# Expert stage of a mixture-of-experts layer: groups of 512 rows in a ring of four buffers, in place of groups of 256 rows in a ring of eight

## The chip, the cores and the metric

One core of one Trainium2 chip. The metric is the device time of one launch in microseconds (us), the median of several runs.

## What is computed

Two transformer layers over x of 128 x 64 x 128 numbers (8192 rows of 128, all float32). Each layer adds a gated cross attention over a context, and then a gated feed-forward part. The feed-forward part of layer 0, which the change touches, is a mixture of E = 8 experts, of which each row uses its best two:

```python
probs = softmax(_ln(xf, ...) @ router_w.T + router_b)
topw, topi = jax.lax.top_k(probs, 2); topw = topw / sum(topw)
def expert(ls, lb, W1, B1, W2, B2):                 # 128 -> 512 -> 128
    h = gelu(_ln(xf, ls, lb) @ W1.T + B1)
    return h @ W2.T + B2
out = sum over the two chosen experts of topw * expert(row)
```

Layer 1 then has an attention of 16 heads of 64 and a feed-forward part with quantised weights and a convolution over three neighbours.

## The kernel before

The program has three blocks, one after the other, and each begins only when every engine and every awaited DMA of the one before is done.

1. `layer0`: attention of layer 0, router, and the sorting of rows. Each expert owns a fixed region of XROWS = 8192 rows in a DRAM buffer (`rows_in`), and GpSimd scatters each row, normalised, to its two slots with indirect DMAs (L796). Ahead of that, SP fills `rows_in` and `rows_out` with zeros, in one DMA each (L269, L271). At the end VectorE makes two tables of NGR entries (L764 to L777): `owner`, the expert of group t, and `row_group`, where its rows lie.
2. `expert_groups`: the experts, group by group. A group is W = GE x P = 256 rows of one expert. A region is rounded up to whole groups, and as the counts are known only on the chip, a fixed number of groups is always worked through: NGR = 2T/256 + E - 1 = 71, the worst case.
3. `attention_ffn`: layer 1. It fetches each row's two results from `rows_out` with indirect DMAs (L1616).

In block 2 each engine runs its own loop, written by the helper `pipelined`: at step s an engine does each of its parts for group s minus that part's lag. For TensorE (PE) a step is: `turn` of group s (transposes of the row tiles into the PSUM tile psX, L881), `hidden` of group s-1 (four matmuls with the first weights, into psH, L890), `project` of group s-2 (with the second weights, into psY, L898). ScalarE (ACT) applies gelu to psH and writes hT (L916). VectorE (DVE) takes psX out as xT with `take_x` (L926), and psY out as yg with `take_y` (L932). GpSimd (POOL) stores yg to `rows_out` (L977). SP loads, for each group, the 579 KB of that expert's weights into wx (L867) and the group's rows into xg (L869). Every weight block is loaded again for each group, also where the expert stays the same.

The names that follow come back below. `x_in`, `w_in`: a group's rows, its weights have landed. `y_ready`: take_y of a group is done. `h_ready`: one gelu is done. The ring of wx and xg has XB = 8 buffers: the load of group t waits until take_y of group t-8 is done. psH holds two groups, by the parity of t.

A float32 matmul or transpose of one line of code shows as instructions of its own on the chip: a matmul as two, a transpose as one. So a group is 2 + 8 + 16 = 26 of them.

Of the kernel before, what the change touches and what calls it, by code (L numbers as in the profile page):

```python
# [104 lines left out]
def layer0(nc, a, X, ident, gate, weight, slot, owner, row_group, att, ffn, prep, xs, ys):  # L105

    with ExitStack() as ctx:
# [129 lines left out]
        @block.sync  # L237
        def _(sp):
            xt = a["x"].rearrange("(t p) d -> p t d", p=P)

            def load_x(c):
                lo, hi = NORMS[c]
                sp.dma_start(X[:, lo:hi, :], xt[:, lo:hi, :]).then_inc(x_in[c], 16)

            def load_ctx(c):
                lo, hi = NORMS[c]
                sp.dma_start(ctxT[:, lo * P:hi * P], a["ctxT"][:, lo * P:hi * P]).then_inc(ctx_in[c], 16)

# [20 lines left out]
            sp.dma_start(xs.rearrange("(g p i) d -> p g (i d)", p=P, i=G4),  # L269
                         zero[:].unsqueeze(1).broadcast_to([P, SLOTS // (G4 * P), G4 * D])).then_inc(s["zero_out"], 16)  # L270
            sp.dma_start(ys.rearrange("(g p i) d -> p g (i d)", p=P, i=G4),  # L271
                         zero[:].unsqueeze(1).broadcast_to([P, SLOTS // (G4 * P), G4 * D])).then_inc(s["clear_out"], 16)
# [212 lines left out]
        def _(dve):  # L485
# [277 lines left out]
            per = float(GE * P)  # L763
# [13 lines left out]
            link(vec.scalar_tensor_tensor(row_group[:], ownerf[:], float(XROWS // (GE * P)), startf[:], ALU.mult, ALU.add))  # L777
# [52 lines left out]
def expert_groups(nc, a, ident, gate, owner, row_group, xs, ys, passed, att, ffn, prep):  # L830

    with ExitStack() as ctx:
# [11 lines left out]
        yg = sb("yg", [P, 2, GE, D])  # L844
# [17 lines left out]
        @block.sync  # L862
        def _(sp):
            def load(t, u, z4, w):
# [6 lines left out]
            pipelined(sp, NGR, [(0, load)], turns=8)  # L871

        @block.tensor
        def _(pe):
            mm = nc.tensor.matmul

            def turn(t, u, z4, w):
                wait(pe, x_in[w], 2 * (t - w) + 16)
# [14 lines left out]
            def project(t, u, z4, w):  # L893
                wait(pe, s["h_ready"], FM * (t + 1))
                wait(pe, s["y_ready"], t - 1)
                for i in range(GE):
# [5 lines left out]
            def weight_sums(t, u, z4, w):  # L902
# [4 lines left out]
            pipelined(pe, NGR, [(0, turn), (1, hidden), (1, weight_sums), (2, project)], turns=8)  # L907

        @block.scalar
        def _(act):  # L910
            def gelu(t, u, z4, w):
# [6 lines left out]
            pipelined(act, NGR, [(0, gelu)], turns=8)  # L918

        @block.vector  # L920
        def _(dve):
            def take_x(t, u, z4, w):
                wait(dve, s["x_ps"], t + 1)
                wait(dve, w_in[w], 2 * (t - w) + 16)
                wait(dve, s["h_ps"], 2 * (t - 1))
# [3 lines left out]
            def take_y(t, u, z4, w):  # L929
                wait(dve, s["y_ps"], t + 1)  # L930
                wait(dve, y_out[u], 8 * (t - u))
                nc.vector.tensor_tensor(yg[:, u, :, :], psY[:, u, 0:GE, :],  # L932
                                        wx[:, w, ob2:ob2 + D].unsqueeze(1).broadcast_to([P, GE, D]),
# [9 lines left out]
            def prepare(t, u, z4, w):  # L943
# [25 lines left out]
            pipelined(dve, NGR, [(0, take_x), (2, take_y), (1, prepare)], turns=8)  # L969

        @block.gpsimd
        def _(pool):
            def store(t, u, z4, w):
# [5 lines left out]
            pipelined(pool, NGR, [(0, store)], turns=8)  # L979
# [708 lines left out]
```

## Time and profile before

| | |
|---|---|
| median of 3 runs | 1678.97 us (1674.92 to 1685.63) |
| profiled execution, its own time | 1674.92 us |
| its span, first to last instruction | 1673.2 us |
| block 2 on PE, first transpose to the end of the last project | 447.0 to about 716.1 us |
| granted TensorE clock, mean of the span | 0.959 |

A page's sums of busy time mix the three blocks. To read block 2, take the views over its own stretch of the time. In a view by line, "us" is busy time and the number behind it the mean of one instruction in ns. The pipelined PE instructions overlap in the records, so the pace of PE is read from starts, not from durations.

### The profile page before, as it was taken

What the parts mean: (1) busy time and instruction counts of PE and PEld (TensorE: products, weight loads), DVE (VectorE), ACT (ScalarE), POOL (GpSimd) and SP (SyncE); (2) the same over time, 40 slices, a digit from 0 to 9 for tenths busy, and PEclk for the clock granted to TensorE, in tenths of its full rate; (3) what the DMA queues carried; (4) which work ended last, traced back from release to release, by engine and by line L of the source; (5) the groups of instructions that cost most, each with busy time, mean ns of one, the idle gap of its engine ahead of it and who ended that gap; (6) DMA issues with size and microseconds to landing.
All of it is one profiled execution on the core that took longest, in us unless ns stands there. A gap on an engine that the chain in (4) does not pass through costs nothing.

```text
span 1673.2 us, 51613 instructions
## 1 busy us (share of the span) xinstructions
PE 1511.3 (90%) x20165; PEld 1236.8 (74%) x20165; DVE 1191.6 (71%) x3036; ACT 983.6 (59%) x1983; POOL 711.4 (43%) x605
## 2 busy tenths in 40 slices
PE   5999999998399999948999999999999999999865
PEld 3777777776299999936887777777778777777643
DVE  5788888898232222246789888888888888877865
ACT  3787877873144444415566666666666666666644
POOL 2335666676311111145755544545444453333300
PEclk9999999997599999969999999999999999999976
DMA  9999940011487777510100000000000000000000
GB/s 303 398 386 381 373 165 26 25 35 38 150 252 232 227 227 228 155 41 25 36 23 16 19 21 21 21 21 24 21 21 21 21 21 12 12 12 15 7 9 17
DMA packets 95622, 169.86 MB, mean 102 GB/s; under 512 B 11984, under 2 KB 43728, under 8 KB 95152
## 3 DMA queue, kind: packets, MB, share of 16 engines
q1 hardware_dynamic: 82800, 140.35, 25.6%
q0 software_dynamic: 11600, 26.10, 4.9%
q8 instruction: 153, 2.51, 0.6%
q10 hardware_dynamic: 1008, 0.40, 0.1%
q14 instruction: 61, 0.50, 0.1%
HBM read 75.71 MB, written 91.10 MB: 100 GB/s over the span
## 4 chain that ended last, share of the span: by engine, by line
PE 25%; DVE 12%; issue 9%; ACT 8%; POOL 1%; DMA 1%; ACTq 0%; DVEq 0%; POOLq 0%
PE L1psM L1176 7%; PE L1psY L1127 3%; PE L1psY L1119 3%; PE L1psY L1134 3%; ACT L1PT L1289 2%; DVE L1am L1535 2%; PE L1psS L1145 2%; ACT L1hc L1306 2%; PE L1psT L1168 2%; DVE L1hs L1530 1%; PE L1psF L1201 1%; PE L1psF L1193 1%; PE L1psT L1154 1%; ACT L1OT L1294 1%; ACT L1KT L1268 1%
## 5 line engine op out<-in xcount | busy, mean ns | idle before, releaser
L1606 POOL TENSOR_TENSOR L1sc<-L1sc,L1rden 128x1024 f32<-128x1024 f32 x64 | 139.5, 2179 | 281.8 <-DVE L1rden L1497 281.7
L916 ACT ACTIVATE GhT<-GpsH,Gwx 128x256 f32<-128x256 f32 x284 | 118.6, 470 | 152.1 <-PE GpsH L890 150.7
L790 POOL TENSOR_TENSOR L0sc<-L0sc,L0top 128x1024 f32<-128x1024 f32 x64 | 121.6, 1900 | 150.5 <-DVE L0top L548 150.3
L1318 ACT ACTIVATE L1z<-L1psF,L1nround,L1scl 128x512 f32<-128x512 f32 x51 | 39.6, 777 | 235.6 <-DVE L1scl L1543 235.6
L1601 POOL TENSOR_TENSOR L1sc<-L1sc,L1top 128x1024 f32<-128x1024 f32 x64 | 121.8, 1904 | 131.1 <-DVE L1top L1488 131.0
L932 DVE TENSOR_TENSOR Gyg<-GpsY,Gwx 128x256 f32<-128x256 f32 x71 | 30.2, 425 | 194.5 <-PE GpsY L898 194.5
L1176 PE MATMUL L1psM<-L1WO,L1OT 128*128 128x128 f32 x1024 | 130.8, 282 | 30.3 <-DVE X L1549 30.2
L1127 PEld LDWEIGHTS L1psY<-L1xnT,L1WQ 128*128 128x128 f32 x1024 | 129.4, 193 | 30.7 <-ACT L1xnT L1263 17.1
L1119 PE MATMUL L1psY<-L1cx,L1WK 128*128 128x128 f32 x1024 | 137.3, 278 | 11.9 <-DMA L1cx<-in_ctxT 11.9
L1176 PEld LDWEIGHTS L1psM<-L1WO,L1OT 128*128 128x128 f32 x1024 | 120.6, 193 | 36.1 <-issue 34.8
L1127 PE MATMUL L1psY<-L1xnT,L1WQ 128*128 128x128 f32 x1024 | 143.0, 284 | 0.0
L977 POOL DMA_DIRECT2D rows_out<-Gyg x71 | 38.4, 541 | 242.7 <-issue 242.7
L898 PEld LDWEIGHTS GpsY<-Gwx,GhT 128*128 128x128 f32 x1136 | 137.8, 192 | 3.6
L1616 POOL DMA_INDIRECT L1yr<-rows_out,slot x128 | 123.1, 961 | 39.5 <-issue 24.1
L796 POOL DMA_INDIRECT rows_in<-L0xr,slot x128 | 124.2, 970 | 34.7 <-issue 31.7
L898 PE MATMUL GpsY<-Gwx,GhT 128*128 128x128 f32 x1136 | 138.2, 275 | 0.0
L890 PE MATMUL GpsH<-GxT,Gwx 128*128 128x256 f32 x568 | 135.8, 382 | 0.0
L1119 PEld LDWEIGHTS L1psY<-L1cx,L1WK 128*128 128x128 f32 x1024 | 126.2, 194 | 12.2 <-DMA L1cx<-in_ctxT 12.1
L1134 PE MATMUL L1psY<-L1WV,L1cx 128*64 128x512 f32 x512 | 126.1, 612 | 9.4 <-ACT L1QT L1273 9.4
L1268 ACT ACTIVATE L1KT<-L1psY 128x512 f32<-128x512 f32 x128 | 77.3, 604 | 65.8 <-PE L1psY L1119 64.5
L890 PEld LDWEIGHTS GpsH<-GxT,Gwx 128*128 128x128 f32 x568 | 103.6, 192 | 11.3
L316 PE MATMUL L0psS<-L0KT,L0QT 32*64 32x256 f32 x1024 | 87.4, 410 | 15.0 <-ACT L0V L446 7.7
(248 smaller groups left out, 3749.7 us busy)
## 6 DMA issues: line engine op xcount, KB each, us to landing
Gwx<-in_experts SPq DMA_DIRECT2D x71, 579.0 KB, 4.1
rows_in<-L0zero SPq DMA_DIRECT2D x1, 33792.0 KB, 93.4
rows_out<-L0zero SPq DMA_DIRECT2D x1, 33792.0 KB, 191.2
Gxg<-rows_in SPq DMA_DIRECT2D x71, 128.0 KB, 3.6
rows_out<-Gyg POOLq DMA_DIRECT2D x71, 128.0 KB, 3.9
L1cx<-in_ctxT SPq DMA_DIRECT2D x64, 64.0 KB, 1.9
out<-X SPq DMA_DIRECT2D x64, 64.0 KB, 1.7
L0ctxT<-in_ctxT SPq DMA_DIRECT2D x1, 2560.0 KB, 18.7
```

Source lines behind the costliest of these rows:

```text
L790: nc.gpsimd.tensor_tensor(sc[:, t % 4, :, :], sc[:, t % 4, :, :], top[:, t % 2, :].unsqueeze(2).broadcast_to([P, H, S]), ALU.subtract).the ...
L796: nc.gpsimd.indirect_dma_start(xs, bass.IndirectOffsetOnAxis(ap=slot[:, t, k:k + 1].bitcast(U32), axis=0), xr[:, t % XR, :], None).then_in ...
L890: last = mm(psH[:, u, m, :], wx[:, w, m * P:(m + 1) * P], xT[:, u, :], start=True, stop=True)
L898: last = mm(psY[:, u, i, :], hT[:, u, m, i * P:(i + 1) * P], wx[:, w, o2 + m * D:o2 + (m + 1) * D], start=(m == 0), stop=(m == FM - 1))
L916: nc.scalar.activation(hT[:, u, m, :], psH[:, u, m, :], ACT.Gelu, bias=wx[:, w, ob1 + m:ob1 + m + 1]).then_inc(s["h_ready"], 1)
L1119: last = mm(psY[:, c, i * P:(i + 1) * P], WK[:, j * P:(j + 1) * P], cx[:, t % CR, :], start=True, stop=True)
L1127: last = mm(psY[:, c, i * P:(i + 1) * P], WQ[:, j * P:(j + 1) * P], xnT[:, t % 2, :], start=True, stop=True)
L1134: last = mm(psY[64 * p:64 * p + 64, b, :], cx[:, t % CR, 64 * b:64 * b + 64], rhs, start=True, stop=True)
L1176: last = mm(psM[:, 1, :], OT[:, t % 2, i, :], WO[:, i, :], start=(i == 0), stop=(i == HP - 1))
L1601: nc.gpsimd.tensor_tensor(sc[:, t % SR, :, :], sc[:, t % SR, :, :], broad(top[:, t % 2, :]), ALU.subtract).then_inc(s["shifted"], 1)
L1606: nc.gpsimd.tensor_tensor(sc[:, t % SR, :, :], sc[:, t % SR, :, :], broad(rden[:, t % 2, :]), ALU.mult).then_inc(s["probs_ready"], 1)
L1616: nc.gpsimd.indirect_dma_start(yr[:, t % YR, k, :], None, ys, bass.IndirectOffsetOnAxis(ap=slot[:, t, k:k + 1].bitcast(U32), axis=0)).then ...
```

## The change

The group grows from 256 to 512 rows (GE is gone, G4 = 4 row tiles of 128). NGR becomes 2 x 16 + 7 = 39. The ring of weights and rows shrinks from eight buffers to four: the load of group t waits for take_y of group t-4. psX, xT, hT, yg and psY grow to 512 columns. psH becomes [P, FM, 512], one group in place of two, and its matmul m of group t waits for the gelu m of group t-1; it signals after each matmul, and not after each second one. The buffers in DRAM grow by the new rounding from 132 to 135 zero-filled pieces of 512 rows. The loops are unrolled over four steps, and not eight.

```diff
-GE = 2
-XB = 8
-NGR = 2 * T // (GE * P) + E - 1
+NGR = 2 * NG + E - 1
-XGROUPS = E * XROWS // (GE * P) + E
-SLOTS = XGROUPS * GE * P
+XGROUPS = E * XROWS // (G4 * P) + E - 1
+SLOTS = XGROUPS * G4 * P
...
-            per = float(GE * P)
+            per = float(G4 * P)
...
-        W = GE * P
-        wx = sb("wx", [P, XB, EXW])
-        xg = sb("xg", [P, XB, GE, D])
+        W = G4 * P
+        wx = sb("wx", [P, 4, EXW])
+        xg = sb("xg", [P, 4, G4, D])
...
-        psH = ctx.enter_context(nc.psum_tensor("GpsH", [P, 2, FM, W], F32))
-        psY = ctx.enter_context(nc.psum_tensor("GpsY", [P, 2, 512 // D, D], F32))
+        psH = ctx.enter_context(nc.psum_tensor("GpsH", [P, FM, W], F32))
+        psY = ctx.enter_context(nc.psum_tensor("GpsY", [P, 2, G4, D], F32))
...
-                wait(sp, s["y_ready"], t - XB + 1)
+                wait(sp, s["y_ready"], t - 3)
...
-                for c in range(2):
-                    wait(pe, s["h_ready"], FM * (t - 2) + 2 * c + 2)
-                    for m in (2 * c, 2 * c + 1):
-                        last = mm(psH[:, u, m, :], wx[:, w, m * P:(m + 1) * P], xT[:, u, :], start=True, stop=True)
-                    last.then_inc(s["h_ps"], 1)
+                for m in range(FM):
+                    wait(pe, s["h_ready"], FM * (t - 1) + m + 1)
+                    mm(psH[:, m, :], wx[:, w, m * P:(m + 1) * P], xT[:, u, :], start=True, stop=True).then_inc(s["h_ps"], 1)
...
-                for i in range(GE):
+                for i in range(G4):
                     for m in range(FM):
                         last = mm(psY[:, u, i, :], hT[:, u, m, i * P:(i + 1) * P], wx[:, w, o2 + m * D:o2 + (m + 1) * D],
...
-                    if m % 2 == 0:
-                        wait(act, s["h_ps"], 2 * t + m // 2 + 1)
-                    nc.scalar.activation(hT[:, u, m, :], psH[:, u, m, :], ACT.Gelu,
+                    wait(act, s["h_ps"], FM * t + m + 1)
+                    nc.scalar.activation(hT[:, u, m, :], psH[:, m, :], ACT.Gelu,
```

What TensorE's queue holds for one step in block 2 (turn, hidden, project), before; the step with the rows of group 5 is shown, the bracket is what an instruction waits for:

```order
L881 MATMUL GpsX<-ident,Gxg 128x128 [waits GxT_ready,Gx_in5]
L881 MATMUL GpsX<-ident,Gxg 128x128
L890 MATMUL GpsH<-GxT,Gwx 128x256 [waits Gh_ready,Gw_in4,GxT_ready]
L890 MATMUL GpsH<-GxT,Gwx 128x256
L890 MATMUL GpsH<-GxT,Gwx 128x256 [waits Gh_ready]
L890 MATMUL GpsH<-GxT,Gwx 128x256
L898 MATMUL GpsY<-Gwx,GhT 128x128 [waits Gy_ready,Gh_ready]
L898 MATMUL GpsY<-Gwx,GhT 128x128 x7
```

And of the changed kernel, the step of group 5, whose rows come in buffer 1 of four:

```order
L879 MATMUL GpsX<-ident,Gxg 128x128 [waits GxT_ready,Gx_in1]
L879 MATMUL GpsX<-ident,Gxg 128x128 x3
L887 MATMUL GpsH<-GxT,Gwx 128x512 [waits Gh_ready,Gw_in0,GxT_ready]
L887 MATMUL GpsH<-GxT,Gwx 128x512 [waits Gh_ready] x3
L894 MATMUL GpsY<-Gwx,GhT 128x128 [waits Gy_ready,Gh_ready]
L894 MATMUL GpsY<-Gwx,GhT 128x128 x15
```

The order of the parts within a step is the same. Transposes go from two to four, the hidden matmuls stay four but are twice as wide, and the project matmuls go from 8 to 16.

On SP, the first load that waits, in the changed kernel: four loads stand ahead of it without a wait. Before, eight did.

```order
L865 DMA Gwx<-in_experts 128x1158
L866 TENSOR_LOAD row_group
L866 ISA x2
L867 ISA
L867 DMA Gxg<-rows_in 128x512
L65 UNCONDITIONAL_BRANCH
L65 ISA
L864 ISA [waits Gy_ready]
L864 TENSOR_LOAD owner
L864 ISA x2
L865 ISA
L865 DMA Gwx<-in_experts 128x1158
```

The wait for `y_ready` has moved ahead of the fifth load, and the row DMA is 128x512 in place of 128x256.

## Rows read from the trace of the kernel before

**Rows 1.** The page: busy time of each engine.
```profile
PE 1511.3 (90%) x20165; PEld 1236.8 (74%) x20165; DVE 1191.6 (71%) x3036; ACT 983.6 (59%) x1983; POOL 711.4 (43%) x605
```
**Rows 2.** Busy time by stretch; columns PE, PEld, DVE, ACT, POOL, clock, DMA share, GB/s.
```profile
452.00:453.00 1.00, 1.00 (x6) 0.81 (x5) 0.09 (x1) 0.51 (x2) 0.00 (x0) 0.72 0.97 333
500.00:600.00 100.00, 100.00 (x700) 94.52 (x700) 24.02 (x54) 44.53 (x107) 14.41 (x27) 1.00 0.73 229
```
**Rows 3.** Who waited for whom, 440 to 730 us: total, times, longest.
```profile
DVE Gyg L932 <- PE GpsY L898: 194.5, 71, 3.1
...
PE GpsX L881 <- DMA Gxg<-rows_in: 28.6, 2, 27.1
```
**Rows 4.** Timeline of PE in block 2: start, us, engine, line, operation.
```profile
553.84 0.38 PE L881 MATMUL GpsX<-ident,Gxg 128*128 128x128 f32 x2
554.06 1.89 PE L890 MATMUL GpsH<-GxT,Gwx 128*128 128x256 f32 x8
555.79 1.95 PE L898 MATMUL GpsY<-Gwx,GhT 128*128 128x128 f32 x16
557.57 0.38 PE L881 MATMUL GpsX<-ident,Gxg 128*128 128x128 f32 x2
```
**Rows 5.** Timeline of block 2's start.
```profile
443.54 0.34 SPq L869 DMA_DIRECT2D Gxg<-rows_in  x1
447.00 0.69 PE L881 MATMUL GpsX<-ident,Gxg 128*128 128x128 f32 x2 [27.09 <-DMA Gxg<-rows_in]
449.24 0.69 PE L881 MATMUL GpsX<-ident,Gxg 128*128 128x128 f32 x2 [1.55 <-DMA Gxg<-rows_in]
449.72 3.30 PE L890 MATMUL GpsH<-GxT,Gwx 128*128 128x256 f32 x8
456.81 0.38 PE L881 MATMUL GpsX<-ident,Gxg 128*128 128x128 f32 x2
```
**Rows 6.** Timeline of block 2's end.
```profile
706.84 0.38 PE L881 MATMUL GpsX<-ident,Gxg 128*128 128x128 f32 x2
716.07 0.42 DVE L932 TENSOR_TENSOR Gyg<-GpsY,Gwx 128x256 f32<-128x256 f32 x1 [1.36 <-PE GpsY L898]
```
**Rows 7.** Timeline of PE in block 3: two matmuls of 512 columns.
```profile
1504.10 1.02 PE L1193 MATMUL L1psF<-L1xqT,F_W 128*128 128x512 f32 x2
1504.96 1.05 PE L1127 MATMUL L1psY<-L1xnT,L1WQ 128*128 128x128 f32 x8
```
**Rows 8.** Groups by line and shape: busy us, mean ns.
```profile
L926 DVE TENSOR_SCALAR GxT<-GpsX,Gwx 128x256 f32<-128x256 f32 x65 | 34.9, 536 | 2.0 <-issue 1.9
L1263 ACT ACTIVATE L1xnT<-L1psM 128x128 f32<-128x128 f32 x64 | 18.3, 285 | 12.3 <-PE L1psM L1111 12.3
L1268 ACT ACTIVATE L1KT<-L1psY 128x512 f32<-128x512 f32 x127 | 76.7, 604 | 49.1 <-PE L1psY L1119 47.8
L1502 DVE TENSOR_TENSOR X<-L1psM,X 128x128 f32<-128x128 f32 x64 | 18.0, 281 | 5.9 <-PE L1psM L1176 5.9
```
**Rows 9.** Timeline: take_y and the loads that it releases; ACT's four gelus.
```profile
554.13 0.42 DVE L932 TENSOR_TENSOR Gyg<-GpsY,Gwx 128x256 f32<-128x256 f32 x1 [2.95 <-PE GpsY L898]
555.12 1.70 ACT L916 ACTIVATE GhT<-GpsH,Gwx 128x256 f32<-128x256 f32 x4 [2.03 <-PE GpsH L890]
555.38 0.33 SPq L867 DMA_DIRECT2D Gwx<-in_experts  x1
556.53 0.33 SPq L869 DMA_DIRECT2D Gxg<-rows_in  x1
```
**Rows 10.** DMA issues: KB each, median us to landing.
```profile
rows_in<-L0zero SPq DMA_DIRECT2D x1, 33792.0 KB, 93.4
Gxg<-rows_in SPq DMA_DIRECT2D x71, 128.0 KB, 3.6
```
**Rows 11.** Timeline of SP: the first zero-fill.
```profile
35.28 0.60 SPq L269 DMA_DIRECT2D rows_in<-L0zero  x1
```
**Rows 12.** GpSimd's scatter in block 1: durations in ns, first and last start.
```profile
L796 POOL DMA_INDIRECT rows_in<-L0xr,slot x128: 954/958/1162, 142.2 to 436.2; - x128
```

More of the change, by code:

```diff
@@ L269, in _ @@
             sp.dma_start(xs.rearrange("(g p i) d -> p g (i d)", p=P, i=G4),
[L270 removed]
+                         zero[:].unsqueeze(1).broadcast_to([P, XGROUPS, G4 * D])).then_inc(s["zero_out"], 16)
             sp.dma_start(ys.rearrange("(g p i) d -> p g (i d)", p=P, i=G4),
[L272 removed]
+                         zero[:].unsqueeze(1).broadcast_to([P, XGROUPS, G4 * D])).then_inc(s["clear_out"], 16)
             for dst, name in F_LOADS:
@@ L863, in _, with load @@
         def _(sp):
-            def load(t, u, z4, w):
-                wait(sp, s["y_ready"], t - XB + 1)
+            def load(t, u, w, z8):
+                wait(sp, s["y_ready"], t - 3)
                 e = sp.value_load(owner[0:1, bass.ds(t, 1)], min_val=0, max_val=E - 1)
@@ L870, in load @@
                              rows_in[bass.ds(g, 1), :, :].rearrange("g p f -> p g f")).then_inc(x_in[w], 16)
-            pipelined(sp, NGR, [(0, load)], turns=8)
+            pipelined(sp, NGR, [(0, load)])
         @block.tensor
@@ L875, in _, with turn, hidden, project @@
             mm = nc.tensor.matmul
-            def turn(t, u, z4, w):
-                wait(pe, x_in[w], 2 * (t - w) + 16)
+            def turn(t, u, w, z8):
+                wait(pe, x_in[w], 4 * (t - w) + 16)
                 wait(pe, s["xT_ready"], t)
-                for i in range(GE):
+                for i in range(G4):
                     last = nc.tensor.transpose(psX[:, i * P:(i + 1) * P], xg[:, w, i, :], ident[:])
                 last.then_inc(s["x_ps"], 1)
-            def hidden(t, u, z4, w):
+            def hidden(t, u, w, z8):
                 wait(pe, s["xT_ready"], t + 1)
-                wait(pe, w_in[w], 2 * (t - w) + 16)
-                for c in range(2):
-                    wait(pe, s["h_ready"], FM * (t - 2) + 2 * c + 2)
-                    for m in (2 * c, 2 * c + 1):
-                        last = mm(psH[:, u, m, :], wx[:, w, m * P:(m + 1) * P], xT[:, u, :], start=True, stop=True)
-                    last.then_inc(s["h_ps"], 1)
-            def project(t, u, z4, w):
+                wait(pe, w_in[w], 4 * (t - w) + 16)
+                for m in range(FM):
+                    wait(pe, s["h_ready"], FM * (t - 1) + m + 1)
+                    mm(psH[:, m, :], wx[:, w, m * P:(m + 1) * P], xT[:, u, :], start=True, stop=True).then_inc(s["h_ps"], 1)
+            def project(t, u, w, z8):
                 wait(pe, s["h_ready"], FM * (t + 1))
                 wait(pe, s["y_ready"], t - 1)
-                for i in range(GE):
+                for i in range(G4):
                     for m in range(FM):
@@ L900, in project, with weight_sums @@
                 last.then_inc(s["y_ps"], 1)
-            def weight_sums(t, u, z4, w):
+            def weight_sums(t, u, w, z8):
                 if isinstance(t, int) and t == 1:
@@ L905, in weight_sums, with gelu, take_x, take_y @@
                     mm(psw[:, 0:2], ones[:], wsum[:], start=True, stop=True).then_inc(sum_ps, 1)
-            pipelined(pe, NGR, [(0, turn), (1, hidden), (1, weight_sums), (2, project)], turns=8)
+            pipelined(pe, NGR, [(0, turn), (1, hidden), (1, weight_sums), (2, project)])
         @block.scalar
         def _(act):
-            def gelu(t, u, z4, w):
+            def gelu(t, u, w, z8):
                 wait(act, s["y_ps"], t - 1)
                 for m in range(FM):
-                    if m % 2 == 0:
-                        wait(act, s["h_ps"], 2 * t + m // 2 + 1)
-                    nc.scalar.activation(hT[:, u, m, :], psH[:, u, m, :], ACT.Gelu,
+                    wait(act, s["h_ps"], FM * t + m + 1)
+                    nc.scalar.activation(hT[:, u, m, :], psH[:, m, :], ACT.Gelu,
                                          bias=wx[:, w, ob1 + m:ob1 + m + 1]).then_inc(s["h_ready"], 1)
-            pipelined(act, NGR, [(0, gelu)], turns=8)
+            pipelined(act, NGR, [(0, gelu)])
         @block.vector
         def _(dve):
-            def take_x(t, u, z4, w):
+            def take_x(t, u, w, z8):
                 wait(dve, s["x_ps"], t + 1)
-                wait(dve, w_in[w], 2 * (t - w) + 16)
-                wait(dve, s["h_ps"], 2 * (t - 1))
+                wait(dve, w_in[w], 4 * (t - w) + 16)
+                wait(dve, s["h_ps"], FM * (t - 1))
                 nc.vector.tensor_scalar(xT[:, u, :], psX[:], wx[:, w, oln:oln + 1], wx[:, w, oln + 1:oln + 2], ALU.mult,
                                         ALU.add).then_inc(s["xT_ready"], 1)
-            def take_y(t, u, z4, w):
+            def take_y(t, u, w, z8):
                 wait(dve, s["y_ps"], t + 1)
                 wait(dve, y_out[u], 8 * (t - u))
-                nc.vector.tensor_tensor(yg[:, u, :, :], psY[:, u, 0:GE, :],
-                                        wx[:, w, ob2:ob2 + D].unsqueeze(1).broadcast_to([P, GE, D]),
+                nc.vector.tensor_tensor(yg[:, u, :, :], psY[:, u, :, :],
+                                        wx[:, w, ob2:ob2 + D].unsqueeze(1).broadcast_to([P, G4, D]),
                                         ALU.add).then_inc(s["y_ready"], 1)
@@ L941, in link, with prepare @@
                 dve.wait_ge(prep_step, n[0])
-            def prepare(t, u, z4, w):
+            def prepare(t, u, w, z8):
                 if not isinstance(t, int):
@@ L968, in prepare, with store @@
                     link(vec.tensor_scalar(q[:], m[:], ROUND, None, ALU.subtract))
-            pipelined(dve, NGR, [(0, take_x), (2, take_y), (1, prepare)], turns=8)
+            pipelined(dve, NGR, [(0, take_x), (2, take_y), (1, prepare)])
         @block.gpsimd
         def _(pool):
-            def store(t, u, z4, w):
+            def store(t, u, w, z8):
                 wait(pool, s["y_ready"], t + 1)
@@ L978, in store @@
                                yg[:, u:u + 1, :, :].rearrange("p o i d -> p o (i d)")).then_inc(y_out[u], 16)
-            pipelined(pool, NGR, [(0, store)], turns=8)
+            pipelined(pool, NGR, [(0, store)])
             for u in range(2):
```

12 lines of the change are left out of this document (6 added, 6 removed).

## The prediction
> **What bounds the kernel now.** Read the page first: PE is busy for 90% of the span [rows 1]. That is a mean over three blocks, so I read block 2 by itself. In the view by stretch, PE is busy for 100.00 of 100.00 us between 500 and 600 us at clock 1.00 (the 2.4 GHz level), while DVE has 24.02, ACT 44.53, POOL 14.41 and the DMA engines a share of 0.73 [rows 2]. Then the waits. DVE waited 194.5 us in 71 times for psY, that is for PE. PE itself waited for the rows' DMA in 2 places only, 28.6 us, of which 27.1 is the time before its first group [rows 3]. So from the third step on nothing holds PE up, and block 2 lasts as long as PE's own work.
>
> The timeline gives the pace. One step of 256 rows goes from the transposes at 553.84 to the next at 557.57. Within it the starts are 553.84, 554.06, 555.79, 557.57: turn 0.22, hidden 1.73, project 1.78 us, 3.73 together and no gap [rows 4]. Over the stage: the turn of step 3 starts at about 456.71 (its matmul record of x2 at 456.81), and the last one, of step 70, at 706.84; (706.84 - 456.81) / 67 = 3.732 us a step [rows 5, 6].
>
> **The number of rows worked through.** The count of groups is the worst case. Before: 71 x 256 = 18176 rows. After: 39 x 512 = 19968 rows, 9.9% more. There are 16384 real ones in both; the rest is padding. This is the change's first effect, and PE pays it in full unless a row becomes cheaper.
>
> **Does a row become cheaper on PE?** Per 512 rows, before two steps: 4 transposes, 16 hidden instructions of 256 columns, 32 project instructions of 128. After: 4, 8 of 512 columns, 32. Only the middle item changes shape. At 256 columns eight instructions take 1.73 us, 0.216 each. At 512 columns block 3 has a pair, started at 1504.10 and followed at 1504.96, 0.43 each [rows 7]. So 16 x 0.216 = 3.46 against 8 x 0.43 = 3.44: nothing visible. A step of the changed kernel is 2 x 3.732 = 7.46 us. Bound from the other side: at 2.4 GHz and two cycles a column (0.216 us is 518 cycles for 256), a step of 256 rows would be 8 x 0.2133 + 16 x 0.1067 + 2 x 0.1067 = 3.63 us of bare columns, so at most 0.10 us of a step is something else. If all of it were paid once a group, the stage would lose 32 x 0.10 = 3.2 us. I take nothing of it.
>
> The Trainium skill's page "TensorE: Matmul & The Clock Gate" (section "Wait — 56ns, not 53.3ns?") has a fixed 2.5 ns or so for each warm matmul over its columns. With two passes an instruction that would give back 8 x 2 x 2.5 = 40 ns a step, an estimate of 1.6 us in 39 steps; the rows above, to 0.01 us, can neither show nor exclude it.
>
> Sum on PE: 39 x 7.464 = 291.1 us, against 71 x 3.732 = 265.0. **+26.1 us.**
>
> **The start.** Before: the first rows are issued at 443.54 and PE begins at 447.00; the second group's rows hold it until 449.24; the first hidden then takes 3.30 us at the low clock, and the clock is between its levels in the stretch 452 to 453 [rows 2, 5]. After: each load is 707 -> 835 KB, at about 330 GB/s 0.4 us more. So the first turn comes at 447.4, the second, one load later (835 KB / 330 = 2.5 us), at about 450.0. Four transposes at the low clock take 0.9, and hidden starts at 450.9. I let the clock rise within this first hidden, as it did at its end before, with half of the work still to go: the half at the low level takes 3.4 us, the rest 1.7, and it ends at 456. Then turn, hidden, the small sums and project, 0.44 + 3.45 + 0.33 + 3.57 = 7.8, bring the fourth turn to 463.9. From 447.0 that is 16.9, of which the work proper (three turns, two hiddens, one project) is 11.8: 5.1 of start-up, against 456.71 - 447.0 - 5.9 = 3.8 before. **+1.2 us** (0 to 3).
>
> **The end.** take_y of the last group is on the path. It grows from 0.42 [rows 6] by 256 columns; 0.42 for 256 and 0.281 for 128 columns [rows 8] make 1.1 ns a column, +0.3 us. The last store is 256 KB and not 128: +0.3 us. **+0.6.** Nothing else stands between it and block 3.
>
> **Gelu and the single psH.** A gelu of 256 columns has a pace of 1.70 / 4 = 0.425 us [rows 9]. ScalarE's copies of 128 and 512 columns take 285 and 604 ns, 0.83 ns a column [rows 8]; so 0.64 us for 512, 2.55 a group. Before, hidden of t could write while gelus of t-1 read. After, hidden m of t waits for gelu m of t-1. Between the two hiddens PE has a project and a turn, 3.57 + 0.44 = 4.0 us, and the last gelu ends about 0.9 us after its hidden. **0 us.** If that cover were gone the price would be some 0.9 us a step, 35 us. DVE: take_x is 0.536 for 256 [rows 8], some 0.8 for 512, with take_y 1.5 us of 7.46. **0.**
>
> **The ring of four.** Here the added wait must be counted through, since SP issues loads in order and PE's turn is behind the last of them. Before, a load had five to six steps, over 18 us, from its release to its use. After, the load of t is released by take_y of t-4, which runs at the start of step t-1, and is needed at step t: one step, 7.46 us. From the turn's start: take_y begins 554.13 - 553.84 = 0.29 later, lasts 0.7, SP issues the weights 555.38 - (554.13 + 0.42) = 0.83 after it, the rows 1.15 after those [rows 9], and they land 3.6 us later [rows 10]. Together 6.6. To this come 128 KB more of rows and 128 KB more of the store issued beside them, 0.8 us at the 333 GB/s of a full stretch [rows 2]: 7.4. That is just inside 7.46. The loop by which a lateness comes back (take_y, load, turn, and the step after) spans two steps, so PE loses only half of what is late. **0 us**; with 229 GB/s, the stage's mean [rows 2], it is 7.7, 0.26 late, 0.13 a step, 36 steps: +5. If the rows' landing doubled with their bytes (to 7.2 us), 2.7 late, +49 us; I stay by the near end since the first load, issued into an idle queue, took 447.00 - 443.54 = 3.5 us for the same path.
>
> **Block 1.** Zero-filling grows by 3 of 132 pieces, 2.3%, so the first fill lands 93.4 x 0.023 = 2.1 us later [rows 10]; issued at 35.3 [rows 11] it still lands near 131, and the first scatter is at 142.2 [rows 12]. The tables shrink (71 to 39 entries), but they end before the last scatter at 436.2, which is what closes the block. **0** both. Block 3 is untouched: **0**.
>
> **Sum:** 26.1 + 1.2 + 0.6 = +27.9 us. On the profiled execution's own time, 1674.92, this gives 1702.8. The median of the runs is 4.05 us above that, so the same step from 1678.97 gives **1706.9 us**, +1.66%. About 1% is what a measurement of this kernel can tell from no change, and this is more.
>
> **The rivals.**
> - *The ring decides* (slower still). Mechanism, place and numbers as above; it sets in once rows land over 7.46 us after the turn. For it: a margin of 0.1 us, and jitter. Against: the half rate of loss. +5 to +20 on top: 1712 to 1727.
> - *Weight loads set PE's pace* (faster). PEld is busy 94.52 of 100 us [rows 2], and the loads go from 71 x 26 = 1846 to 39 x 44 = 1716. If they were the bound, the stage would be 265.0 x 1716 / 1846 = 246.3, -18.7, and with start and end 1678.97 - 16.9 = 1662. Against: eight loads take 1.73 us where columns are 256, and sixteen take 1.78 where they are 128 [rows 4]; the pace follows columns. It decides only if a 512-column instruction took 0.22 us, and rows 7 have 0.43. The skill's page "Perfetto Trace Analysis" (section "Identifying the Most-Contended Engine") says to judge TensorE's headroom by LDWEIGHTS' busy share; by that the engine is full, with which the 100% and the missing gaps agree.
> - *A fixed part per group comes back* (within 1%). The 0.10 us of a step above, and start-up costs that don't grow, give +22; to come below +16.8 some 10 us more would have to come from places that the rows don't show, about 1692.
> - *psH blocks PE.* +35: 1742. Against: 4.0 us of cover for 0.9.
>
> **Chances.** Forecast 0.77; ring 0.12; weight loads 0.03; within 1% 0.06; psH 0.02. The range: low end from +22 and the lowest run of before, 1697; high end from the ring's +5 and a median some 4 us up, 1716. Slower by over 1%: 0.77 + 0.12 + 0.02 less a little for scatter, 0.90; same 0.07; faster 0.03.
>
> **What would show it.** Right: 39 steps of 7.43 to 7.50 us, no idle time of PE for rows' DMA after the second group, hidden instructions at 0.43 us, block 2 on PE of 296 to 298 us from its first transpose. Ring: idle time of PE before GpsX, waiting for the DMA of Gxg, in most steps, and steps over 7.55 us. psH: PE waiting for ACT before GpsH. Weight loads: steps of about 6.3 us. The prediction is wrong if block 2 changes by less than 17 us, or if blocks 1 or 3 move by more than 3.

## The result, and the profile after

The changed kernel takes 1707.57 us (median of four runs, 1700.8 to 1711.07). In the same batch the kernel before took 1678.96 us. The ratio is 1.0162, with a 95% interval of 1.0140 to 1.0184: slower by 28.6 us, where 27.9 was forecast. The profiled execution took 1699.43 us, with a span of 1697.8.

The page of the changed kernel, busy time of each engine; the instructions of PE are fewer, their time is more.
```profile
PE 1530.3 (90%) x20035; PEld 1196.4 (70%) x20035; DVE 1183.3 (70%) x2972; ACT 973.6 (57%) x1855; POOL 694.6 (41%) x573
```
The view by stretch of the changed kernel, inside block 2 (columns as in [rows 2]).
```profile
500.00:600.00 100.00, 100.00 (x586) 73.80 (x585) 20.06 (x28) 36.53 (x54) 7.21 (x14) 1.00 0.45 146
```
PE is still busy for all of the 100 us. Weight loads fell from 94.52 us of 100 to 73.80 [rows 2], DMA share from 0.73 to 0.45, and GpSimd's time halved. All of that was off the path, and none of it shows in the time.

The timeline of PE in the changed kernel: the start of block 2, and the first step at its steady pace.
```profile
445.10 1.12 PE L879 MATMUL GpsX<-ident,Gxg 128*128 128x128 f32 x4 [29.09 <-DMA Gxg<-rows_in]
448.33 1.11 PE L879 MATMUL GpsX<-ident,Gxg 128*128 128x128 f32 x4 [2.11 <-DMA Gxg<-rows_in]
449.24 5.17 PE L887 MATMUL GpsH<-GxT,Gwx 128*128 128x512 f32 x8
454.24 0.60 PE L879 MATMUL GpsX<-ident,Gxg 128*128 128x128 f32 x4
...
461.91 0.60 PE L879 MATMUL GpsX<-ident,Gxg 128*128 128x128 f32 x4
462.35 3.60 PE L887 MATMUL GpsH<-GxT,Gwx 128*128 128x512 f32 x8
465.78 3.73 PE L894 MATMUL GpsY<-Gwx,GhT 128*128 128x128 f32 x32
469.35 0.60 PE L879 MATMUL GpsX<-ident,Gxg 128*128 128x128 f32 x4
```
Read the starts of the last four: turn 0.44, hidden 3.43, project 3.57, together 7.44. Eight hidden instructions in 3.43 us are 0.43 each. Two steps of before are 7.46 [rows 4]. A row costs PE what it cost before, and there are 9.9% more rows.

From the first turn to the fourth it is 16.8 us (before 9.8 [rows 5]). The last of the 39 turns starts at 724.24, so the 35 steps from the fourth turn have a mean of 262.33 / 35 = 7.495 us. Most are 7.44 to 7.45. Eleven are longer, and one by more than a microsecond. The timeline around that one, PE and SP's queue:
```profile
484.24 0.60 PE L879 MATMUL GpsX<-ident,Gxg 128*128 128x128 f32 x4
487.10 0.33 SPq L867 DMA_DIRECT2D Gxg<-rows_in  x1
492.86 0.66 PE L879 MATMUL GpsX<-ident,Gxg 128*128 128x128 f32 x4 [1.02 <-DMA Gxg<-rows_in]
```
That step lasts 8.62 us. Its rows were issued at 487.10, 2.9 us after the turn before (the forecast had 2.97), and here they landed 5.8 us later, not 4.3. The mean is 0.055 us above 7.44, so the eleven cost 35 x 0.055 = 1.9 us in all. That is the whole price of the ring of four. The trace names the rows' DMA for the long one only; that the other ten, each longer than 7.44 by 0.03 to 0.14 us, are the ring's too is shown by experiments 2 and 10, where no step is longer than 7.45.

The waits of the changed kernel from 440 us on, the ones that answer to [rows 3]; PE has none for ScalarE.
```profile
DVE Gyg L927 <- PE GpsY L894: 228.0, 39, 6.4
PE GpsX L879 <- DMA Gxg<-rows_in: 32.2, 3, 29.1
```
The groups by line of the changed kernel: the gelus, take_y, the hidden matmuls.
```profile
L911 ACT ACTIVATE GhT<-GpsH,Gwx 128x512 f32<-128x512 f32 x156 | 107.2, 687 | 187.9 <-PE GpsH L887 187.4
L927 DVE TENSOR_TENSOR Gyg<-GpsY,Gwx 128x512 f32<-128x512 f32 x39 | 27.0, 692 | 228.0 <-PE GpsY L894 228.0
L887 PE MATMUL GpsH<-GxT,Gwx 128*128 128x512 f32 x312 | 141.9, 598 | 0.0
```
Four gelus of 0.687 take 2.7 us of the step. The DMA issues of the changed kernel (KB each, median us to landing):
```profile
rows_in<-L0zero SPq DMA_DIRECT2D x1, 34560.0 KB, 95.6
Gwx<-in_experts SPq DMA_DIRECT2D x39, 579.0 KB, 4.2
Gxg<-rows_in SPq DMA_DIRECT2D x39, 256.0 KB, 4.3
rows_out<-Gyg POOLq DMA_DIRECT2D x39, 256.0 KB, 4.3
```

**The end of the block.** The timeline of the changed kernel, from the last take_y to the first DMA of block 3.
```profile
742.46 0.69 DVE L927 TENSOR_TENSOR Gyg<-GpsY,Gwx 128x512 f32<-128x512 f32 x1 [2.88 <-PE GpsY L894]
744.43 0.54 POOL L972 DMA_DIRECT2D rows_out<-Gyg  x1 [3.03 <-issue]
750.38 0.82 SPq L1085 DMA_DIRECT2D L1cx<-in_ctxT  x2
```
It is 7.9 us from 742.46 to 750.38. Before, it is 10.0 from take_y at 716.07 [rows 6]; the timeline of the kernel before has the first DMA of block 3 at 726.04.
```profile
726.04 1.77 SPq L1090 DMA_DIRECT2D L1cx<-in_ctxT  x4
```
So the end became 2.0 us shorter (9.97 to 7.92), where 0.6 us longer was forecast. The view of waits behind [rows 3] has a line on it: GpSimd's first work of block 3 waited 8.5 us for L832, the line that closes block 2.
```profile
POOL L1yr L1616 <- POOLq L832: 8.5, 1, 8.5
```
What fills this wait is no busy time of any engine. It appears when the closing line is looked at by itself. The view of that one line in the kernel before, GpSimd's part (ns, then the start in us; a DRAIN is the instruction with which an engine's queue closes the block):
```profile
L832 POOLq COMPARE_BRANCH  x1: 38/38/38, 719.8 to 719.8; - x1
L832 POOLq DRAIN  x1: 5858/5858/5858, 719.9 to 719.9; - x1
```
And in the changed kernel:
```profile
L830 POOLq COMPARE_BRANCH  x1: 38/38/38, 746.7 to 746.7; - x1
L830 POOLq DRAIN  x1: 3245/3245/3245, 746.9 to 746.9; - x1
```
The last store has landed, GpSimd has left its loop, and then its drain takes 5.86 us in the one and 3.24 us in the other. The other engines had finished theirs, and wait for it.

The profiled executions compare as follows (us):

| stretch | before | changed | difference |
|---|---|---|---|
| up to the first turn (block 1) | 447.0 | 445.1 | -1.9 |
| first turn to last take_y | 269.1 | 297.4 | +28.3 |
| last take_y to block 3 | 9.97 | 7.92 | -2.05 |
| block 3 | 947.2 | 947.4 | +0.2 |

The sum is +24.6, as for the spans. The two own times differ by 24.5 (1699.43 - 1674.92), the medians by 28.6, since this profiled execution lay 8.1 us under its median and that of before 4.0 under its own.

### The profile page after: what moved, and what is told of

It is laid out like the page before. It is cut to its first block, busy times and chain, and to the rows that moved or that the text cites. A ratio compares the mean times of both kernels' runs of the same rounds, so it can differ in the third digit from the quotient of the medians.

```text
span 1697.8 us, 50196 instructions
## 1 busy us (share of the span) xinstructions
PE 1530.3 (90%) x20035; PEld 1196.4 (70%) x20035; DVE 1183.3 (70%) x2972; ACT 973.6 (57%) x1855; POOL 694.6 (41%) x573
## 4 chain that ended last, share of the span: by engine, by line
PE 25%; DVE 12%; issue 9%; ACT 8%; POOL 1%; DMA 0%; ACTq 0%; DVEq 0%; POOLq 0%
PE L1psM L1171 7%; PE L1psY L1122 3%; PE L1psY L1129 3%; PE L1psY L1114 3%; ACT L1PT L1284 2%; DVE L1am L1530 2%; PE L1psS L1140 2%; PE L1psT L1163 2%; ACT L1hc L1301 2%; DVE L1hs L1525 1%; PE L1psF L1188 1%; PE L1psF L1196 1%; PE L1psT L1149 1%; ACT L1OT L1289 1%; ACT L1KT L1263 1%
## 5 line engine op out<-in xcount | busy, mean ns | idle before, releaser
L911 ACT ACTIVATE GhT<-GpsH,Gwx 128x512 f32<-128x512 f32 x156 | 107.2, 687 | 187.9 <-PE GpsH L887 187.4
L927 DVE TENSOR_TENSOR Gyg<-GpsY,Gwx 128x512 f32<-128x512 f32 x39 | 27.0, 692 | 228.0 <-PE GpsY L894 228.0
L894 PEld LDWEIGHTS GpsY<-Gwx,GhT 128*128 128x128 f32 x1248 | 145.2, 192 | 17.7 <-issue 17.7
L894 PE MATMUL GpsY<-Gwx,GhT 128*128 128x128 f32 x1248 | 145.6, 275 | 0.0
L887 PE MATMUL GpsH<-GxT,Gwx 128*128 128x512 f32 x312 | 141.9, 598 | 0.0
L972 POOL DMA_DIRECT2D rows_out<-Gyg x39 | 21.1, 542 | 288.4 <-issue 288.4
L1509 DVE SCALAR_TENSOR_TENSOR L1hc<-L1psF,F_taps,L1hc 128x504 f32<-128x504 f32 x60 | 44.5, 742 | 78.8 <-ACT L1hc L1301 78.7
## 6 DMA issues: line engine op xcount, KB each, us to landing
rows_in<-L0zero SPq DMA_DIRECT2D x1, 34560.0 KB, 95.6
```

The source lines that it names most:

```text
L887: mm(psH[:, m, :], wx[:, w, m * P:(m + 1) * P], xT[:, u, :], start=True, stop=True).then_inc(s["h_ps"], 1)
L894: last = mm(psY[:, u, i, :], hT[:, u, m, i * P:(i + 1) * P], wx[:, w, o2 + m * D:o2 + (m + 1) * D], start=(m == 0), stop=(m == FM - 1))
L911: nc.scalar.activation(hT[:, u, m, :], psH[:, m, :], ACT.Gelu, bias=wx[:, w, ob1 + m:ob1 + m + 1]).then_inc(s["h_ready"], 1)
```

## The experiments

Twelve kernels ran. Ratios are to the kernel before in the same batch, with the 95% interval.

**1. Seven more groups, nothing else.** The kernel before with its groups of 256 rows, but 78 of them: as many rows as the changed kernel works through. The added groups hold padding.
```diff
-NGR = 2 * T // (GE * P) + E - 1
+NGR = 2 * T // (GE * P) + E - 1 + 7
-XGROUPS = E * XROWS // (GE * P) + E
+XGROUPS = E * XROWS // (GE * P) + 2 * E
```


> The kernel before with 78 groups of 256 rows in place of 71: the seven added groups hold padding only, so the rows worked through are 78 x 256 = 19968, as in the changed kernel (39 x 512). Theory (the time follows the count of rows on TensorE): 7 x 3.73 = +26 us, 1705 us, steps still 3.73. Rival (a good part of the change's loss is due to the wider group, its ring, its start or its end): the change costs more than this kernel by that part, so this one is clearly nearer to before than the change; if the wider group gives something back, this one is slower than the change.

Measured: 1708.58 us, ratio 1.0165 (1.0123 to 1.0206). Its steps are those of before, 3.73 us in the mean, as in its timeline:
```profile
600.08 0.38 PE L881 MATMUL GpsX<-ident,Gxg 128*128 128x128 f32 x2
603.82 0.38 PE L881 MATMUL GpsX<-ident,Gxg 128*128 128x128 f32 x2
```
The row count alone gives the changed kernel's time. Width, ring, psH, DMA traffic and the end together are worth nothing that these medians can show; their intervals, of 7 us to either side here and of 4 for the changed kernel, leave room for parts that cancel, and the traces have some: 1.9 us of late turns on the one side, a drain of 3.24 us in place of this kernel's 6.43 on the other.

**2. The changed kernel with a ring of eight.** Takes the added wait away (the semaphores' counts go with it).
```diff
-        wx = sb("wx", [P, 4, EXW])
-        xg = sb("xg", [P, 4, G4, D])
+        wx = sb("wx", [P, 8, EXW])
+        xg = sb("xg", [P, 8, G4, D])
...
-                wait(sp, s["y_ready"], t - 3)
+                wait(sp, s["y_ready"], t - 7)
```


> The changed kernel (groups of 512) with the ring of weights and rows back at eight buffers. Theory (the ring of four is just deep enough; in the profile of the changed kernel its 35 steady steps take 7.495 us each where an undisturbed one takes 7.445): steps of 7.44 to 7.45, so 1.5 to 2 us faster than the changed kernel, 1705 us. Rival (the ring of four costs much): 5 us or more faster than the changed kernel.

Measured: 1705.22 us, 1.0141 (1.0096 to 1.0186). Against the changed kernel's 1.0162 the difference is inside the intervals. The trace is finer than the times: from the fourth turn on all steps are 7.44 or 7.45 us and none waits for rows. The end is 7.9 us, as with the ring of four.

**3. The kernel before with a ring of four.** The ring's price where a step is half as long.
```diff
-XB = 8
+XB = 4
```


> The kernel before (groups of 256) with the ring cut to four buffers and nothing else. Theory (a load needs some 6.5 us from the start of the step in which take_y frees its buffer, and TensorE loses half of what is late since the loop spans two steps): 6.5 - 3.73 = 2.8 late, 1.4 a step, steps of 5.1 us, +95 us, 1770 us, with TensorE idle before GpsX for the DMA of Gxg in most steps. If TensorE loses all of what is late: +190 us. Rival (the depth of the ring doesn't matter, as loads land 4 us after their issue): +0 to +20 us.

Measured: 1773.06 us, 1.0543 (1.0500 to 1.0586). The waits from 440 us on, and the timeline of this kernel:
```profile
PE GpsX L881 <- DMA Gxg<-rows_in: 104.6, 50, 29.0
```
```profile
602.42 0.43 PE L881 MATMUL GpsX<-ident,Gxg 128*128 128x128 f32 x2
604.89 0.33 SPq L869 DMA_DIRECT2D Gxg<-rows_in  x1
608.77 0.43 PE L881 MATMUL GpsX<-ident,Gxg 128*128 128x128 f32 x2 [2.36 <-DMA Gxg<-rows_in]
```
The rows issued at 604.89 land for the turn at 608.77. This step has 6.35 us and the next 3.84; such pairs of 10.2 us follow one another here, 5.10 a step, and the mean of the stage is 5.20. The loop spans two steps, so PE loses half of what a load is late. That is the rule by which the forecast had counted, and here it carries 93 us. In the changed kernel the same ring costs 1.9 us, since its step is 7.44 us long.

**4. One psH in the kernel before.** 256-row groups, but every group in the same half of psH, with the wait for the gelus of the group before.
```diff
-                    wait(pe, s["h_ready"], FM * (t - 2) + 2 * c + 2)
+                    wait(pe, s["h_ready"], FM * (t - 1) + 2 * c + 2)
...
-                        last = mm(psH[:, u, m, :], wx[:, w, m * P:(m + 1) * P], xT[:, u, :], start=True, stop=True)
+                        last = mm(psH[:, 0, m, :], wx[:, w, m * P:(m + 1) * P], xT[:, u, :], start=True, stop=True)
```


> The kernel before (groups of 256) with a single psH: the hidden pair of group t waits for the gelus of group t-1, as in the changed kernel. Theory (a project and a turn, 2.0 us here, stand between the two hiddens and cover the 0.9 us by which the last gelu ends after its hidden): 0, within 2 us of before. Rival (the second psH was needed): TensorE waits for ScalarE before GpsH in each step, +0.5 us or more a step, +35 us.

Measured: 1679.99 us, 0.9994 (0.9975 to 1.0013). PE has no wait for ScalarE, and the view by stretch is that of before:
```profile
500.00:600.00 100.00, 100.00 (x699) 94.51 (x698) 23.94 (x54) 44.53 (x108) 14.03 (x26) 1.00 0.71 231
```
With groups of 256 rows the second half of psH was not needed, and the changed kernel, which has none, shows no wait of PE for ScalarE either.

**5. Groups of 128 rows.** The opposite direction: 135 groups, 17280 rows, 5% less than before (psX and psH keep their 256 columns, of which 128 are used).
```diff
-GE = 2
+GE = 1
```


> The kernel before with groups of 128 rows: 135 of them, 17280 rows in place of 18176, ring of eight. Each group still loads its 579 KB of weights. Theory: TensorE alone would need 135 x 1.87 = 252 us (-13), but SP issues two DMAs a group at 1.1 us each, 2.2 us a group, and 707 KB less 64 KB a group is 95 MB in all, so SP and the DMA engines set the pace, about 2.2 to 2.4 us a step, 297 to 324 us for the stage: +32 to +58, 1712 to 1738 us, with TensorE idle before GpsX for the DMA of Gxg. Rival (only the count of rows matters): -13 us, 1667 us.

Measured: 1797.92 us, 1.0715 (1.0675 to 1.0754). The expectation had the loads as the bound; slower was right, its cause and size were not. The waits of this kernel from 440 us on:
```profile
DVE Gyg L932 <- DMA rows_out<-Gyg: 257.8, 103, 5.1
PE GpsX L881 <- DVE GxT L926: 86.5, 71, 3.2
```
take_y of group t waits until the store of t-2 has left its one of two buffers; a store lands 3.7 us after its issue, and that issue comes over a microsecond after take_y, while two steps of PE would be 3.7 us. VectorE stands, take_x stands behind it in order, and PE behind take_x. A step is 2.86 us.

**6. Groups of 128 rows with four buffers for yg** (and four semaphores for them).
```diff
-        yg = sb("yg", [P, 2, GE, D])
+        yg = sb("yg", [P, 4, GE, D])
```


> Groups of 128 as in e5_128_groups, with four yg buffers in place of two. e5 took 2.86 us a step with VectorE waiting in 103 of 135 steps for the landing of the store two groups before (3.8 us after its issue). Theory: with four buffers that wait goes, and SP's two issues a group (2.2 to 2.3 us) set the step: 135 x (2.86 - 2.25) = -82 us against e5, 1715 us, the +32 to +58 over before that was expected of e5. Rival (the DMA engines, 0.8 busy in e5, or another wait take over at once): 1760 us or more.

Measured: 1744.16 us, 1.0376 (1.0333 to 1.0419). The wait for the store is gone and some 55 us with it, but this is less than the theory had asked. The stretch and the waits of this kernel:
```profile
500.00:600.00 100.00, 86.50 (x687) 79.39 (x686) 28.21 (x82) 45.60 (x160) 21.51 (x40) 1.00 0.90 291
```
```profile
PE GpsX L881 <- DMA Gxg<-rows_in: 74.4, 69, 29.1
```
A step is 2.47 us: SP issues a pair of loads every 2.4 us, and the DMA engines are 0.90 busy. Which of the two ends first is not settled.

**7. Only as many groups as hold rows: 37 of 512.** For these inputs 37 groups of 512 rows, or 68 of 256, hold rows; the rest of the 39 or 71 is the bound for any input, which this kernel and the next leave out.
```diff
-NGR = 2 * NG + E - 1
+NGR = 37
```


> The changed kernel with 37 groups in place of 39: with these inputs 37 hold rows, the two left out hold none (the bound for any input is dropped). Theory (each group costs one step of TensorE, empty or not): -2 x 7.45 = -14.9 us against the changed kernel, 1692 us. Rival (empty groups at the end are hidden behind something else): less than 5 us.

Measured: 1691.6 us, 1.0059 (1.0031 to 1.0087), 16.0 us under the changed kernel's 1707.57 of another batch, or 8.0 a group, where two steps of 7.44 are 14.9.

**8. Only as many groups as hold rows: 68 of 256.**
```diff
-NGR = 2 * T // (GE * P) + E - 1
+NGR = 68
```


> The kernel before with 68 groups in place of 71: with these inputs 68 hold rows (the bound for any input is dropped). Theory: -3 x 3.73 = -11.2 us, 1669 us. With the run of 37 groups of 512 (18944 rows against 17408): a difference of 22 to 23 us between the two, the same price per row as between the change and before.

Measured: 1667.88 us, 0.9935 (0.9901 to 0.9968): 12.5 us for three groups in the medians, where their 3.73 us each are 11.2. Even without the worst-case bound the wide groups lose, 23.7 us in this batch, since each expert's last group is padded to 512 and not 256 rows: 37 x 512 = 18944 rows against 68 x 256 = 17408.

**9. Ring of four, rows ahead of weights.** Experiment 3 with the two loads of a group exchanged.
```diff
-                e = sp.value_load(owner[0:1, bass.ds(t, 1)], min_val=0, max_val=E - 1)
-                sp.dma_start(wx[:, w:w + 1, :], a["experts"][bass.ds(e, 1), :, :].rearrange("e p f -> p e f")).then_inc(w_in[w], 16)
                 g = sp.value_load(row_group[0:1, bass.ds(t, 1)], min_val=0, max_val=XGROUPS - 1)
                 sp.dma_start(xg[:, w:w + 1, :, :].rearrange("p o i d -> p o (i d)"),
                              rows_in[bass.ds(g, 1), :, :].rearrange("g p f -> p g f")).then_inc(x_in[w], 16)
+                e = sp.value_load(owner[0:1, bass.ds(t, 1)], min_val=0, max_val=E - 1)
+                sp.dma_start(wx[:, w:w + 1, :], a["experts"][bass.ds(e, 1), :, :].rearrange("e p f -> p e f")).then_inc(w_in[w], 16)
```


> Groups of 256 with a ring of four as in e3_256_ring4, but SP issues the rows of a group ahead of its weights. Theory (what was late in e3 were the rows, issued 1.15 us behind the weights and landing behind their 579 KB; the weights are needed a step later, by hidden): the rows land some 4.1 us after the turn that their release follows, 0.3 to 0.5 late, so steps of 3.9 to 4.0 us and +12 to +20 us over before in place of +93. Rival (the weights' landing decides, or the DMA engines' load): +80 us or more, as in e3.

Measured: 1686.4 us, 1.0051 (1.0028 to 1.0073). 87 of the 93 us of experiment 3 are back, more than expected. The DMA issues of this kernel (KB each, us to landing) say why; in experiment 3 the same rows take 3.5.
```profile
Gwx<-in_experts SPq DMA_DIRECT2D x71, 579.0 KB, 3.7
Gxg<-rows_in SPq DMA_DIRECT2D x71, 128.0 KB, 2.0
```
128 KB land 2.0 us after their issue when they go ahead of the 579 KB, and 3.5 when they go behind. They are also issued some 1.15 us sooner, so the rows come 2.6 us earlier than in experiment 3. What waits for the weights now is take_x, mostly with slack in its step; the steps have a mean of 3.82 us, 0.09 over those of before.

**10. The changed kernel, rows ahead of weights** (the same exchange).


> The changed kernel (groups of 512, ring of four) with a group's rows issued ahead of its weights. Theory (the little that the ring of four costs is the rows' lateness, 0.05 us a step): steps of 7.44 to 7.45 as with the ring of eight, -2 us, 1705 us. Rival (the weights, now issued last, become what take_x waits for and hold up TensorE): steps over 7.5 us, 1708 us or more.

Measured: 1704.31 us, 1.0124 (1.0088 to 1.0160). From the fourth turn on steps have a mean of 7.443, the longest 7.45. As in experiment 2 the late turns go and little is won, since there was 1.9 us to win.

**11 and 12. Stores on ScalarE's queue.** These ask what the end of the block consists of. GpSimd's drain, read in each trace, against the stores that it had issued:

| kernel | stores | drain, us | us a store |
|---|---|---|---|
| experiment 7 | 37 of 256 KB | 3.087 | 0.083 |
| changed, experiments 2 and 10 | 39 of 256 KB | 3.245 | 0.083 |
| experiment 8 | 68 of 128 KB | 5.613 | 0.083 |
| before, experiments 3, 4 and 9 | 71 of 128 KB | 5.858 | 0.083 |
| experiment 1 | 78 of 128 KB | 6.430 | 0.082 |

From 37 to 78 it follows the count of stores, and not the size of one. Each store is one step of GpSimd's loop, which also counts up a semaphore and loads a register, so the count of stores is the count of these too. In both kernels the GpSimd block is then taken out as a whole, and ScalarE issues a group's store after the gelus of its step (the count of a semaphore for which nobody waits goes too).
```diff
+            def store(t, u, z4, w):
+                wait(act, s["y_ready"], t + 1)
+                g = act.value_load(row_group[0:1, bass.ds(t, 1)], min_val=0, max_val=XGROUPS - 1)
+                act.dma_start(rows_out[bass.ds(g, 1), :, :].rearrange("g p f -> p g f"),
+                              yg[:, u:u + 1, :, :].rearrange("p o i d -> p o (i d)")).then_inc(y_out[u], 16)
-            pipelined(act, NGR, [(0, gelu)], turns=8)
+            pipelined(act, NGR, [(0, gelu), (2, store)], turns=8)
```
The kernel before with it:


> The kernel before, with the stores of yg issued by ScalarE (after the gelus of its step) and not by GpSimd. The theory comes from the drains at the end of block 2: GpSimd's takes 5.86 us with 71 stores, 3.24 with 39, 3.09 with 37, 5.61 with 68, 6.43 with 78, so 0.08 us for each store that its queue has issued. Theory: without stores GpSimd's drain is under 0.5 us, the tail (last take_y to the first DMA of block 3) falls from 9.9 to 4 to 4.5, steps stay at 3.73 since ScalarE has 2 us free between its gelus and the next hidden; median 5 to 6 us below before, ratio 0.9965. Rival: the 5.86 us is a wait for something else (the last landing, block 3's code), then the tail stays at 9 to 10 us with the time in another engine's drain, ratio 1.000. Second rival: the issue on ScalarE (about 0.8 us) delays gelus, steps over 3.75, slower than before.

The changed kernel with it:


> The changed kernel with the stores of yg issued by ScalarE and not by GpSimd. If the drain follows the number of stores on GpSimd's queue, this one has only 3.2 us to lose: tail 7.9 to 4.5 or 5, median 3 us below the changed kernel, and the distance between this kernel and the one of 256-row groups with ScalarE's stores becomes 26.1 + 1.2 + 0.6 + 1.8 = about 30 us (27 to 32), where the drain had hidden 2.6 of it. If the drain follows the width of a store, the tails of the two kernels with ScalarE's stores still differ by about 2 us, the 512-row one shorter. Ratio to before 1.0145.

Measured: experiment 11, the kernel before with ScalarE's stores, 1674.33 us, ratio 0.9963 (0.9949 to 0.9977). It is faster than both kernels, and keeps the 71 groups that serve any input. Experiment 12: 1699.75 us, 1.0113 (1.0092 to 1.0134). The line that closes the block, in experiment 11:
```profile
L832 POOLq DRAIN  x1: 34/34/34, 450.9 to 450.9; - x1
L832 ACTq DRAIN  x1: 14/14/14, 729.8 to 729.8; - x1
```
and the timeline of its end:
```profile
726.78 0.42 DVE L940 TENSOR_TENSOR Gyg<-GpsY,Gwx 128x256 f32<-128x256 f32 x1 [1.36 <-PE GpsY L898]
730.03 1.29 SPq L1086 DMA_DIRECT2D L1cx<-in_ctxT  x3
```
The end is 3.3 us, not 10.0. In experiment 12 it is 3.8. The drain is gone with the stores, and nothing has taken its place. The steps stay at 3.73 and 7.44 us, so ScalarE had room for the issue.

The distance between experiments 12 and 11 is 25.4 us in the medians, not the 30 expected. Two parts of that sum were not there: with stores landing in 2.2 us and rows in 3.3, no turn of experiment 12 was late after the fourth (1.8 expected), and the start of experiment 11 took 11.4 us from the first to the fourth turn, in a profile of one execution, where before had 9.8. 26.1 + 1.2 + 0.5 - 1.6 = 26.2 is what its own terms then give. The start wanders by as much from one execution to the next (next section), so this part is no effect of the stores.

## Why the prediction was right, and which of its steps were not

| term | forecast | measured | from |
|---|---|---|---|
| PE, undisturbed steps | +26.1 | +25.2 | 39 x 7.44 - 71 x 3.732 |
| late turns (ring of four) | 0 | +1.9 | 11 of 35 steps |
| start-up | +1.2 | +1.2 | first to fourth turn 16.8, forecast 16.9; before 9.8; one execution of each |
| gelu, single psH, VectorE | 0 | 0 | no wait of PE for them; experiment 4 |
| end | +0.6 | -2.0 | 7.92 against 9.97 |
| block 1, block 3 | 0, 0 | -1.9, +0.2 | one execution of each |
| sum | +27.9 | +24.6, medians +28.6 | |

The direction and the size rest on the first term. That the medians came within 1 us of the forecast is luck: the terms of the two profiled executions add up to 3.3 us less, and the interval of the ratio, 1.0140 to 1.0184, is 23.5 to 30.9 us and holds both.

**The bound and the count of rows** held, and experiment 1 shows them alone: 7 more groups of the old kind give 1.0165, the change 1.0162. In the medians, which are coarser than the steps of 7.44 and 3.73, each group of 512 costs 8.0 us (experiment 7 against the changed kernel) and each of 256 3.6 to 4.2 (experiment 8, by the ratio and by the medians).

**The hidden instruction of 512 columns** was priced at 0.43 us from another block's pair [rows 7] and has 0.43. An undisturbed step is 0.02 us under two of before. That is some 0.9 us in 39 steps, of the size of the "fixed part" that the forecast had bounded by 0.10 a step and left at nothing. The Trainium skill's fixed cost of a matmul (page "TensorE: Matmul & The Clock Gate", section "Wait — 56ns, not 53.3ns?") had led to an estimate of 1.6 us; the rows have about half of it.

**Weight loads** were no bound: their busy share fell by 20.7 us of 100 and the pace stayed. The 94.52 of before [rows 2] was a full-looking lane beside the one that decided. Judged by this share, as the prediction judged the kernel before, the changed one would have a quarter of the engine free, where PE was busy for all of the 100 us. A rival that scales by its count would have given steps of 6.3 us.

**The ring of four** was counted to within 0.1 us of the step for its issues (2.97 us after the turn, measured 2.9), and the landing 4.4 (measured 4.3). The term of the sum was mis-sized by leaving out the spread about the median: one landing of 5.8 us and ten steps slightly too long, 1.9 us in all. The prediction had named it a sign of being right that PE has no idle time for rows after the second group; there was one such wait, of 1.02 us. The rule of half the lateness held in experiment 3.

**The start-up** was met to 0.1 us, and that is luck too. From the first to the fourth turn, other profiles of kernels that begin block 2 with the same loads took 10.9, 11.6, 11.3 and 11.4 us with groups of 256 (experiments 1, 4, 8 and 11; before 9.8) and 15.3 and 17.0 with groups of 512 (experiments 7 and 12; changed 16.8). The three turns, two hiddens and one project in it differ by 5.9 us, and the means of these times, 11.02 and 16.35, by 5.3. So a price of the start is not shown.

**The end** is the step that failed. "Nothing else stands between it and block 3" was read from views that leave out a drain, as they count busy time only, and passed over the wait of 8.5 us for L832 and the 10.0 us that the timeline shows between the last take_y and block 3. take_y grew by 0.27 us as forecast; the drain that was not in the sum shrank from 5.86 to 3.24, by 2.6 us. 0.6 - 2.6 = -2.0 is what was measured. That GpSimd's drain grows with the steps of its loop, one store in each, is shown by five counts in ten kernels. That the block waits for it is shown by taking the loop away. Which instruction of the step it is, is not.

**Block 1** is the same code but for the zero fill (95.6 us, forecast 95.5) and the tables. Its first turn came anywhere between 445.1 and 456.6 us in the fourteen profiled executions, so the -1.9 is well inside what it wanders. This wandering is also of the size of the run-to-run spread, some 10 us.

## What to carry to other kernels

When PE is full, first count the rows that the padding adds, since a wider tile is paid in padding and repaid only where a row gets cheaper; 9.9% more rows cost PE 9.5% more time here (25.2 us on 265.0), and an experiment that adds the same rows in the old shape settles it. Before narrowing a ring, walk one load round its loop (release, issue, landing, use) and hold that against the step: the same ring of four costs 2 us with steps of 7.44 us and 93 us with steps of 3.73, and the order of two DMAs in one queue decides 87 of these. Look at the closing line of each block by itself: a drain on GpSimd, in no sum of busy time, held all engines for 5.9 us, and moving the loop of plain stores to an engine with room removed it.

## What was unexpected of the hardware

- **GpSimd's drain came to 0.083 us for each step of its loop with one store**, from 37 to 78 steps, though all stores had landed. Whether the store, the register load or the count in the step is what it follows was not taken apart. It is not linear beyond: with 135 stores (experiments 5 and 6) it was 1.94 and 2.10 us. Block 1 ends with a drain of 2.35 us in every profile. What bounds it is open. The Trainium skill, page "VectorE: DVE Perf Modes", section "The DRAIN you can't avoid", tells of drains of some 12 ns on all five engines before and after a kernel's own work. Those that close block 2 here are others: in the kernel before they take 129 ns on SP, 464 on VectorE, 869 on ScalarE, 2200 on TensorE and 5858 on GpSimd.
- **Plain stores landed sooner when ScalarE issued them**: 128 KB in 3.3 us against 3.9, 256 KB in 2.2 against 4.3 (experiments 11 and 12 against before and changed). The Trainium skill, page "DMA: Bandwidth & Descriptors", section "Issuing engine by pattern", has simple stores on Sync's queue, and the queues of Sync and ScalarE as generally faster than GpSimd's. The runs go the same way but do not single out the queue: GpSimd's own stores of 128 KB landed in 2.1 us in experiment 9, where only SP's loads had changed.
- **A small DMA behind a large one** on SP's queue lands 3.5 us after its issue, ahead of it 2.0 (experiments 3 and 9). The stores from GpSimd gained too, 3.8 to 2.1 us, and why was not taken apart.
